# Node stage of a graph-gated expert layer: the head product with its weights held in four column groups

## The chip, the cores and the metric

The kernel runs on one core of a Trainium2 chip. The metric is the device time of one execution in microseconds (us), shown as the median of several runs. Five engines work side by side, each in the order of its own program, and meet through semaphores: TensorE (PE, matrix products; its weight loads are listed as PEld), VectorE (DVE), ScalarE (ACT), GpSimd (POOL) and SyncE (SP, which issues transfers).

## The reference, cut to what matters

A two-layer network on 8192 tokens (8 x 32 x 32) of 256 channels. Layer 0 is attention and then a gated expert block; layer 1 is a quantised 3x3 convolution and then another gated expert block. Both expert blocks contain the stage that is changed:

```python
t = t + ffn(layernorm(t), W_gat, att_src, att_dst, ..., edge_index)
# inside ffn, x_flat = layernorm(t), M = 8192 tokens
h     = (x_flat @ W_gat).reshape(M, HEADS, NUM_EXPERTS)   # 16 columns
a_src = (h * att_src).sum(-1)                             # 4 columns
a_dst = (h * att_dst).sum(-1)                             # 4 columns
e     = leaky_relu(a_src[src] + a_dst[dst], 0.2)          # per edge, softmax over edges
...                                                       # gates from the aggregated messages
out   = sum_e gate_e * (gelu(x @ W1[e] + b1[e]) @ W2[e] + b2[e])
```

The stage needs, for every token, 24 numbers: 16 of h, 4 of a_src, 4 of a_dst. The kernel folds the two attention vectors into the weight matrix, so all 24 come from one product of the normalised tokens (256 channels) with a 256 x 24 matrix `wg`.

## The kernel before

The program runs attention, expert block 0, convolution, expert block 1 one after the other. Each expert block is built by `ffn_layer`. Its first part, the node stage, loops over NBLK = 16 blocks of MT = 512 tokens; a block is MTT = 4 tiles of 128 tokens. The 256 channels are KK = 2 halves of 128.

For block b the engines do the following.

- DVE: `moments(b)` (mean and variance), `scan(b)` (work on a slice of the edge list that has nothing to do with tokens), `normal(b)` (waits for the square root from ACT, takes the reciprocal, line 1464, and writes the normalised tokens `xn`, line 1468), then `drain(b-1)` (copies the head results of the block before out of PSUM, lines 1475 and 1476).
- PE: `turned(b)` waits for `xn` and turns it into channel-major order by 8 transpositions (line 1176, into `ps_r`); then `pre(PRE_NODES[b])`; then `heads(b)` (line 1187, into `ps_h`).
- ACT: the square root `sd` of block b (line 1380), two copies of the turned block out of PSUM to `xnT` (line 1386), the store of `xnT`, then `pre(PRE_NODES[b])`, its own half of the expert work.

`heads(b)` in the kernel before: for each of 4 token tiles and 2 channel halves, the 128 x 128 tokens are loaded as weights and the 24 columns of `wg` stream past. The result lies with tokens on partitions, as `drain` wants it.

`pre(n)` is filler. The experts' products (`up`, line 1128, then GELU on ACT, line 1333, then `down`, line 1139) are a long list of units that may run at any time before the end of the block, and `pre(n)` issues the next n units on PE and on ACT. A unit on PE is one `up` (2 products of 512 columns) and four `down` products of the pair before (none in the first four units, which have no pair before). A unit on ACT is one GELU and, in every second unit, a copy out of PSUM (line 1347, none for the first pair) and a fill of PSUM with the bias (line 1358). How many units each block gets is written out by hand:

```python
PRE_NODES = (0, 0, 0, 1, 1, 1, 2, 2, 2, 2, 2, 2, 2, 2, 2, 2)

for b in range(NBLK):          # PE
    turned(b)
    pre(PRE_NODES[b])
    heads(b)
```

So blocks 0 to 2 have no filler, 3 to 5 one unit, 6 to 15 two. After block 15 PE goes on with more units, and DVE, after `drain(15)`, with the sorting of the edge lists.

In fp32 every product of PE shows in the trace as two records (a weight load and a product each), and a transposition as one.

Of the kernel before, what the change touches and what calls it, by code (L numbers as in the profile page):

```python
# [10 lines left out]
ACT = mybir.ActivationFunctionType  # L11
# [6 lines left out]
P = 128  # L18
TPB = L // P
NT = M // P  # L20
KK = C // P
# [631 lines left out]
GH, GE = 4, 4  # L653
GF = GH * GE
HSW = GF + GH
SUMW = GH + GF
ROWW = GH + SUMW
NE = 1048576
# [28 lines left out]
MTT = MT // P  # L687
# [9 lines left out]
PRE_NODES = (0, 0, 0, 1, 1, 1, 2, 2, 2, 2, 2, 2, 2, 2, 2, 2)  # L697
# [8 lines left out]
def ffn_layer(nc, tag, x_in, x_out, w, consts, tT, ys, hs_rows, found, more, spots):  # L706

    with ExitStack() as ctx:
        semaphores = Semaphores(nc, ctx)

        def sem(name):
            return semaphores.new(f"{tag}_s_{name}")
# [6 lines left out]
        sb = tensors(ctx)  # L719
        ident = sb("ident", [P, P])  # L720
# [4 lines left out]
        places = sb("places", [P, JT], F16)  # L725
        iota = sb("iota", [P, P], BF16)
        part = sb("part", [P, 3])
        wg = sb("wg", [P, KK, GF + 2 * GH])
        a_s = sb("a_s", [P, GF])
        a_d = sb("a_d", [P, GF])  # L730
        vec = sb("vec", [P, 3, GF])
# [28 lines left out]
        with ExitStack() as loaded:  # L760
            sb = tensors(loaded)
            src = sb("src", [P, 2, ECH], I32)
            dst = sb("dst", [P, 2, ECH], I32)
        sb = tensors(ctx)
# [11 lines left out]
        with ExitStack() as el:  # L776
            sb = tensors(el)
            key = sb("key", [P, EC])
            fa = sb("fa", [P, ECH])
            fb = sb("fb", [P, ECH])  # L780
            ia = sb("ia", [P, ECH], I32)
            ib = sb("ib", [P, ECH], I32)
            ic = sb("ic", [P, ECH], I32)
            picked = sb("picked", [P, LROUNDS * LC])
            m128 = sb("m128", [P, LC])
            lo = sb("lo", [P, RC, 2], BF16)
            hi = sb("hi", [P, RC, 2], BF16)
            cand = sb("cand", [P, RC])
            late = sb("late", [P, LATE * RC])
            segs = sb("segs", [P, EC // SEG])  # L790
            lsegs = sb("lsegs", [P, EC // LSEG])
            zero = sb("zero", [P, P], BF16)
            nodes = ExitStack()
            sb = tensors(nodes)
            xt = sb("xt", [P, 2, MTT, C])
            xn = sb("xn", [P, 2, MTT, C])
            xnT = sb("xnT", [P, 2, KK, MT])
            stats = sb("stats", [P, MTT, 6])
            mv = sb("mv", [P, MTT, 2])
            ve = sb("ve", [P, MTT])  # L800
            sd = sb("sd", [P, MTT])
            rstd = sb("rstd", [P, MTT])
            tmp = sb("tmp", [P, MTT, GF])
            with ExitStack() as coded:
                code = tensors(coded)("code", [P, EC], I32)
            with ExitStack() as sorted_:
                sb = tensors(sorted_)
                g = sb("g", [P, JT, HSW])
                raw = sb("raw", [P, JT], I32)
                order = sb("order", [P, JT], I32)  # L810
                i_src = sb("i_src", [P, JT], I32)
                cf = sb("cf", [P, JT])
                cb = sb("cb", [P, JT], BF16)
                keep = sb("keep", [P, 2, JT])
                ge = sb("ge", [P, NT + 1])
                has = sb("has", [P, NT])
                at_row = sb("at_row", [P, 2, NT])
                i_row = sb("i_row", [P, 2, 2, NT], I32)
                work = sb("work", [P, NT // 2, JT], BF16)
                slot_of = sb("slot_of", [P, 2, JT])  # L820
            nodes.close()
            with ExitStack() as hots:
                sb = tensors(hots)
                one_lo = sb("one_lo", [P, 2, HIST, P], BF16)
                one_hi = sb("one_hi", [P, 2, HIST, NT], BF16)

        with ExitStack() as em:
            sb = tensors(em)
# [36 lines left out]
        def bank(name):  # L865
# [5 lines left out]
        ps_h, ps_c = bank("ph"), bank("pc")  # L871
        iota_ps = ps_c[:, 0:P]
        sums = late[:, 0:2 * P]
        h_node = ps_h[:, 0:MTT * (GF + 2 * GH)].rearrange("p (t f) -> p t f", f=GF + 2 * GH)
        hist = ps_h[:, 0:2 * P]
        turned_hist = ps_h[:, 2 * P:2 * P + NT]
        rank = ps_r[0][:, 0:RANK * P].rearrange("p (a b) -> p a b", b=P)
# [5 lines left out]
        s_ve, s_sd, s_xn, s_tr, s_xnT, s_h, s_hsb, s_hs, s_free = (  # L883
            sem(k) for k in ("ve", "sd", "xn", "tr", "xnT", "h", "hsb", "hs", "free"))
        s_tot, s_top, s_one, s_hist, s_round, s_loop, s_own, s_all, s_nums, s_m8, s_more, s_list0 = (
            sem(k) for k in ("tot", "top", "one", "hist", "round", "loop", "own", "all", "nums", "m8", "more", "list0"))
        s_m128, s_rest, s_wx = sem("m128"), sem("rest"), sem("wx")
        s_w = sem("w")
        s_summed, s_counted = sem("summed"), sem("counted")
        s_t = [sem("t0"), sem("t1")]  # L890
        s_y = [sem(f"y{k}") for k in range(YB)]
# [212 lines left out]
        def _(pe):  # L1104
# [52 lines left out]
            def pre(n):  # L1157
                experts(n, 0, PRE_PAIRS)
# [6 lines left out]
            for d in ps_d:  # L1165
                for c in range(4):
                    ins = pe.matmul(d[:, P * c:P * c + P], blank[:, :], blank[:, :], start=(c == 0), stop=(c == 3), skip_group_check=True)
# [10 lines left out]

            def heads(b):
                pe.wait_ge(s_xnT, 2 * b + 2)  # L1180
                if b >= 1:
                    pe.wait_ge(s_hsb, b)
                else:
                    pe.wait_ge(s_wx, 1)
                for t in range(MTT):
                    for c in range(KK):
                        ins = pe.matmul(h_node[:, t, :], xnT[:, b % 2, c, P * t:P * t + P], wg[:, c, :],
                                        start=(c == 0), stop=(c == KK - 1))
                ins.then_inc(s_h, 1)

            for b in range(NBLK):
                turned(b)
                pre(PRE_NODES[b])
                heads(b)

            def chunk(q, width, one_at):
                pe.wait_ge(s_one, one_at)
# [52 lines left out]
            def unit_products(x, n):  # L1250
                each = IDX // RANK
                with pe.Fori(0, n) as i:
                    for h in range(each):
# [17 lines left out]
                      skip_group_check=True)  # L1271
# [15 lines left out]
            with pe.Fori(0, n) as i:  # L1287
                chunk(0, 16, i + (CHUNKS1 + 1))
            pe.matmul(hist.rearrange("p (k j) -> p k j", k=2), zero[:, :], spread(zero[:, :], 2, P), start=False, stop=True,
                      skip_group_check=True).then_inc(s_loop, 1)  # L1290
            pe.wait_ge(s_summed, 1)
            for k in range(2):
                ins = pe.matmul(turned_hist, sums[:, P * k:P * k + P], ident[:, NT * k:NT * k + NT], start=(k == 0), stop=(k == 1),
                                skip_group_check=True)
# [18 lines left out]
        def _(act):  # L1313
# [58 lines left out]
            def pre(n):  # L1372
                experts(n, 0, PRE_PAIRS)
# [3 lines left out]
            for b in range(NBLK):  # L1377
                s = b % 2
                act.wait_ge(s_ve, b + 1)
                act.activation(sd[:, :], ve[:, :], ACT.Sqrt).then_inc(s_sd, 1)  # L1380
                act.wait_ge(s_tr, b + 1)
                if b >= 2:
                    act.wait_ge(s_h, b - 1)
                    act.wait_ge(s_tT[s], 16 * (b // 2))
                for c in range(KK):
                    act.activation(xnT[:, s, c, :], ps_r[c][:, :], ACT.Copy).then_inc(s_xnT, 1)
                act.wait_ge(s_xnT, 2 * b + 2)
                act.dma_start(tT[b, :, :, :].rearrange("p k l -> p (k l)"),
                              xnT[:, s, :, :].rearrange("p k l -> p (k l)")).then_inc(s_tT[s], 16)
                if b == 2:  # L1390
                    for k in range(2):
                        act.wait_ge(s_tT[k], 16)
                        load_tokens(k)
                pre(PRE_NODES[b])
            pre(PRE_LISTS)
            pre(HALVES0 // 2)
            pre(PRE_UNIT)
# [36 lines left out]
        def _(dve):  # L1434
            steps = [0]

            def then(ins):
                steps[0] += 1
                ins.then_inc(s_vec, 1)
                dve.wait_ge(s_vec, steps[0])  # L1440
# [57 lines left out]
            dve.wait_ge(s_mem, 1)  # L1498
            dve.wait_ge(s_const, CONSTS)
            then(dve.tensor_copy(iota_ps, iota[:, :]))  # L1500
            for k, by in enumerate((a_s, a_d)):
                then(dve.tensor_tensor(tmp[:, 0:KK, :], wg[:, :, 0:GF], by[:, :].unsqueeze(1).to_broadcast([P, KK, GF]), ALU.mult))
                then(dve.tensor_reduce(wg[:, :, GF + GH * k:GF + GH * k + GH], tmp[:, 0:KK, :].rearrange("p t (h e) -> p t h e", e=GE),
                                       AX.X, ALU.add))
# [289 lines left out]
            with dve.Fori(0, n) as m:  # L1794
# [19 lines left out]
                for k in range(SPOTS):  # L1814
                    ins = dve.tensor_tensor(owned[:, k, :, :], spot[:, k, :, :], own[:, :, k].unsqueeze(2).to_broadcast([P, JT, GH]), ALU.mult)
# [17 lines left out]
                for h in range(GH):  # L1833
                    ins = dve.tensor_tensor(pay[:, GE * h:GE * h + GE, :], g[:, :, GE * h:GE * h + GE].rearrange("p j e -> p e j"),
                                            xe[:, 1, h:h + 1, :].to_broadcast([P, GE, JT]), ALU.mult)
# [3 lines left out]
                for k in range(GF):  # L1839
                    ins = dve.tensor_tensor_scan(rows[:, :, 2 * GH + k], fac[:, k // GE, :], pay[:, k, :], 0.0, ALU.mult, ALU.add)  # L1840
# [20 lines left out]
                for h in range(GH):  # L1861
                    cols = slice(GH + GE * h, GH + GE * h + GE)
                    dve.tensor_tensor(state[:, :, cols], state[:, :, cols], ye[:, 0, :, h:h + 1].to_broadcast([P, NT, GE]), ALU.mult)
                    ins = dve.tensor_tensor(sum2[:, :, cols], last[:, GE * h:GE * h + GE].unsqueeze(1).to_broadcast([P, NT, GE]),
                                            ye[:, 1, :, h:h + 1].to_broadcast([P, NT, GE]), ALU.mult)
# [16 lines left out]
                for h in range(GH):  # L1882
                    cols = slice(GH + GE * h, GH + GE * h + GE)
                    dve.tensor_tensor(state[:, :, cols], state[:, :, cols], ye[:, 0, :, h:h + 1].to_broadcast([P, NT, GE]), ALU.mult)
                    ins = dve.tensor_tensor(sum2[:, :, cols], res[:, :, GH + GH + GE * h:GH + GH + GE * h + GE],
                                            ye[:, 1, :, h:h + 1].to_broadcast([P, NT, GE]), ALU.mult)
# [61 lines left out]
            for i, (kind, t) in enumerate(TAIL_ORDER):  # L1948
                if kind == "stored":
                    b = t % 3  # L1950
# [325 lines left out]
```

## Time and profile before

| what | value |
|---|---|
| median of 3 runs | 4097.9 us (4090.67 to 4099.19) |
| the profiled execution, its own time | 4094.64 us |
| span from first to last instruction in its profile | 4092.9 us |
| PE busy | 3513.5 us, 86% |
| DVE busy | 2885.9 us, 71% |
| ACT busy | 1489.9 us, 36% |
| mean granted clock of PE | 0.935 of full speed |

The span is cut by stage: attention up to about 1255 us, expert block 0 with its node stage at 1264 to 1429 us, the convolution, and expert block 1 with its node stage at 2807 to 2972 us. Busy shares are means over stages with different limits, so what the change is worth has to be read inside the node stage.

### The profile page before, as it was taken

How to read it: one execution, taken by the hardware profiler on the slowest of the kernel's cores; microseconds unless marked ns; L12 is line 12 of the kernel's file. 1: busy time of each engine (PE TensorE's matmuls, PEld its weight loads, DVE VectorE, ACT ScalarE, POOL GpSimd, SP SyncE). 2: the span in 40 equal slices, each digit the busy share in tenths (PEclk: the TensorE clock that was granted, in tenths of full speed). 3: DMA queues.
4: the chain of work that ended last, by engine and by line, in shares of the span. 5: the costliest groups of instructions: out<-in, count | busy, mean ns of one | idle time of the engine just before them, and what ended most of it. 6: DMA issues, size and time to landing. Idle time of an engine off the chain costs nothing. (4 is left out here: it accounts for less than half of the span.)

```text
span 4092.9 us, 49913 instructions
## 1 busy us (share of the span) xinstructions
PE 3513.5 (86%) x16818; PEld 2016.4 (49%) x16818; DVE 2885.9 (71%) x6290; ACT 1489.9 (36%) x2073; POOL 1616.9 (40%) x1146
## 2 busy tenths in 40 slices
PE   4999999999985999969878987585999969878987
PEld 2233333333324765646555654464665646555655
DVE  2676676676666798797779336876788797778337
ACT  2565565555552632212223321231632212223321
POOL 2776676666770000058863401000000048872500
PEclk9999999999995999989989998786999989989999
DMA  3000000010005410001121347215410001122337
GB/s 145 11 22 11 32 32 13 20 32 22 11 21 200 163 53 27 32 22 41 32 62 56 138 147 280 78 64 199 174 48 32 32 22 36 37 42 70 138 133 273
DMA packets 151250, 307.24 MB, mean 75 GB/s; under 512 B 24932, under 2 KB 107492, under 8 KB 145892
## 3 DMA queue, kind: packets, MB, share of 16 engines
q1 hardware_dynamic: 100516, 186.28, 12.7%
q10 hardware_dynamic: 25920, 94.38, 6.0%
q0 software_dynamic: 24576, 23.41, 3.3%
q8 instruction: 149, 2.44, 0.3%
q14 instruction: 89, 0.73, 0.1%
HBM read 186.18 MB, written 117.83 MB: 74 GB/s over the span
## 5 line engine op out<-in xcount | busy, mean ns | idle before, releaser
L1128 PE MATMUL l_pu<-l_tt,l_w 128*128 128x512 f32 x2048 | 1005.3, 612 | 52.7 <-ACT l_hid L1333 38.9
L1139 PE MATMUL l_pd<-l_w,l_hid 128*128 128x256 f32 x4096 | 985.2, 383 | 12.2 <-ACT l_hid L1333 12.2
L1139 PEld LDWEIGHTS l_pd<-l_w,l_hid 128*128 128x128 f32 x4096 | 782.2, 193 | 310.9 <-issue 226.7
L1333 ACT ACTIVATE l_hid<-l_pu,l_b 128x512 f32<-128x512 f32 x512 | 349.9, 687 | 1177.7 <-PE l_pu L1128 1170.1
L389 DVE TENSOR_TENSOR at_pr<-at_ps,at_decay 128x1024 f32<-128x1024 f32 x512 | 600.7, 1215 | 179.7 <-PE at_ps L503 178.7
L307 ACT ACTIVATE at_ab<-at_pr 128x1024 f32<-128x1024 f32 x512 | 537.1, 1055 | 435.6 <-DVE at_pr L389 392.1
L258 POOL TENSOR_TENSOR at_ab<-at_ab 128x1024 f32<-128x1024 f32 x256 | 601.2, 2372 | 176.8 <-ACT at_ab L307 176.8
L1128 PEld LDWEIGHTS l_pu<-l_tt,l_w 128*128 128x128 f32 x2048 | 388.4, 196 | 322.7 <-issue 300.4
L1073 POOL DMA_INDIRECT l_g<-hs_rows,l_i_src x336 | 409.6, 1219 | 102.5 <-issue 102.5
L1066 POOL DMA_INDIRECT spots<-l_ad,l_i_row x128 | 160.4, 1253 | 608.2 <-DVEq L1731 569.8
L503 PE MATMUL at_ps<-at_qr,at_kr 32*128 32x512 f32 x2048 | 348.9, 643 | 13.9 <-issue 8.9
L1199 PE MATMUL l_ph<-l_one_lo,l_one_hi 128*128 128x256 bf16 x1104 | 137.3, 281 | 172.1 <-DVE l_one_hi L1525 172.1
L522 PE MATMUL at_ps_av<-at_pr,at_v 128*32 128x512 f32 x2048 | 277.0, 608 | 6.9 <-ACT at_o L315 5.1
L1525 DVE TENSOR_TENSOR l_one_lo<-l_iota,l_lo 128x4096 bf16<-128x4096 bf16 (+1 forms) x72 | 158.1, 2196 | 123.8 <-PE l_ph L1199 123.1
L542 PE MATMUL at_ps<-at_xnT,at_wt 128*128 128x512 f32 x512 | 239.0, 610 | 6.8 <-DVE at_t L410 4.1
L1347 ACT ACTIVATE l_yst<-l_pd 128x512 f32<-128x512 f32 x224 | 133.8, 597 | 249.9 <-PE l_pd L1139 249.9
L503 PEld LDWEIGHTS at_ps<-at_qr,at_kr 32*128 32x128 f32 x2048 | 106.7, 184 | 234.0 <-issue 168.0
L1358 ACT ACTIVATE l_pd<-l_b 128x512 f32<-128x512 f32 x256 | 153.9, 601 | 168.9 <-DVEq L1967 114.6
L1199 PEld LDWEIGHTS l_ph<-l_one_lo,l_one_hi 128*128 128x128 bf16 x1104 | 106.3, 100 | 202.6 <-DVE l_one_hi L1525 187.9
L1954 DVE SCALAR_TENSOR_TENSOR l_xo<-l_yb,l_gates,l_xo 128x256 f32<-128x256 f32 x448 | 187.3, 480 | 15.5 <-DMA l_yb<-ys 7.9
L1082 POOL DMA_INDIRECT l_res<-found,l_i_row x128 | 122.7, 958 | 180.1 <-DMA found<-l_rows 141.7
L542 PEld LDWEIGHTS at_ps<-at_xnT,at_wt 128*128 128x128 f32 x512 | 92.9, 191 | 153.7 <-issue 125.6
(362 smaller groups left out, 4169.2 us busy)
## 6 DMA issues: line engine op xcount, KB each, us to landing
ys<-l_yst ACTq DMA_DIRECT2D x112, 512.0 KB, 2.7
l_yb<-ys SPq DMA_DIRECT2D x28, 2048.0 KB, 10.1
l_tt<-tT ACTq DMA_DIRECT2D x36, 512.0 KB, 3.4
at_xt<-in_x SPq DMA_DIRECT2D x16, 1024.0 KB, 5.3
l_xt<-x SPq DMA_DIRECT2D x32, 512.0 KB, 4.1
tT<-l_xnT ACTq DMA_DIRECT2D x32, 512.0 KB, 4.6
l_xo<-x SPq DMA_DIRECT2D x28, 512.0 KB, 4.9
x<-at_xt SPq DMA_DIRECT2D x8, 1024.0 KB, 4.3
```

The costliest lines, as they stand in the source:

```text
L258: pool.tensor_tensor(size(2 * k, p), size(2 * k, p), size(2 * k + 1, p), ALU.add).then_inc(s_sum, 1)
L307: act.activation(size(n // 2, n % 2), pr[:, n % 4, :, :], ACT.Abs).then_inc(s_a, 1)
L389: dve.tensor_tensor(pr[:, n % 4, :, :], ps[slot("s", n)][:, :, :], decay[:, h:h + 2, first:first + HALF], ALU.mult).then_inc(s_ring[slot(" ...
L503: ins = pe.matmul(ps[slot("s", n)][:, jj, :], kr[rows, hq, P * kb:P * kb + P], qr[rows, hq, HALF * qn:HALF * qn + HALF], start=True, stop= ...
L522: ins = pe.matmul(ps_av[KD * j:KD * j + KD, :], v[:, kb, KD * h:KD * h + KD], pr[:, (2 * u + j // 2) % 4, j % 2, :], start=(kb == 0), stop ...
L542: ins = pe.matmul(ps[slot(what, i)][:, s, :], wt[:, 2 * (i // 2) + s, k, P * hq:P * hq + P], xnT[:, k, HALF * (i % 2):HALF * (i % 2) + HAL ...
L1073: pool.indirect_dma_start(g[:, j, :], None, hs_rows[:, :], bass.IndirectOffsetOnAxis(ap=i_src[:, j:j + 1].bitcast(U32), axis=0)).then_inc( ...
L1128: ins = pe.matmul(ps_u[q % 2][:, :], w1[:, e, c, P * q:P * q + P], tt[:, s, c, :], start=(c == 0), stop=(c == KK - 1))
L1139: ins = pe.matmul(ps_d[r // 2][:, C * (r % 2):C * (r % 2) + C], hid[:, k % 2, c, P * r:P * r + P], w2[:, k % GE, c, :], start=False, stop= ...
L1199: ins = pe.matmul(hist, one_hi[:, q % 2, j:j + 2, :].rearrange("p a b -> p (a b)"), one_lo[:, q % 2, j:j + 2, :].rearrange("p a b -> p (a ...
L1333: act.activation(hid[:, k % 2, q, :], ps_u[q % 2][:, :], ACT.Gelu, bias=b1[:, k % GE, q:q + 1]).then_inc(s_act, 1)
L1954: ins = dve.scalar_tensor_tensor(xo[:, b, r, :], yb[:, b, MTT * q + r, :], gates[:, MTT * t + r, q:q + 1], xo[:, b, r, :], ALU.mult, ALU.add)
```

## The change

The head product is turned round. Now `wg`, padded with zeros from 24 to 32 columns (`HEADS`), is the stationary operand, and 128 tokens stream past it. A 32-column weight fills a quarter of the PE array's columns; the four token tiles of a block go to the four quarters (`tile_position=(0, 32*t)`). The result `h_cols` has head columns on partitions, 32 per token tile, so it must be turned back: ACT copies it from PSUM to `hT`, and PE turns all four tiles with one 128 x 128 transposition into `ps_h`, where `drain` reads as before with a row pitch of 32 instead of 24.

The order within a block changes too. Before: `turned`, all filler units, `heads`. After: `turned`, all filler units but one, `heads`, the last filler unit, `heads_by_row`. ACT's copy to `hT` has the same place in its program: all units but one, the copy, the last unit.

```diff
+HEADS = P // 4
-        wg = sb("wg", [P, KK, GF + 2 * GH])
+        wg = sb("wg", [P, KK, HEADS])
+            hT = sb("hT", [P, P])
-        h_node = ps_h[:, 0:MTT * (GF + 2 * GH)].rearrange("p (t f) -> p t f", f=GF + 2 * GH)
+        h_node = ps_h[:, 0:MTT * HEADS].rearrange("p (t f) -> p t f", f=HEADS)
+        h_cols = ps_c[:, P:2 * P]
+        s_hT, s_hTs = sem("hT"), sem("hTs")
             def heads(b):
                 pe.wait_ge(s_xnT, 2 * b + 2)
+                if b == 0:
+                    pe.wait_ge(s_wx, 1)
+                for c in range(KK):
+                    for t in range(MTT):
+                        ins = pe.matmul(h_cols[HEADS * t:HEADS * t + HEADS, :], wg[:, c, :], xnT[:, b % 2, c, P * t:P * t + P],
+                                        start=(c == 0), stop=(c == KK - 1), tile_position=(0, HEADS * t), skip_group_check=True)
+                ins.then_inc(s_hT, 1)
+
+            def heads_by_row(b):
+                pe.wait_ge(s_hTs, b + 1)
                 if b >= 1:
                     pe.wait_ge(s_hsb, b)
-                else:
-                    pe.wait_ge(s_wx, 1)
-                for t in range(MTT):
-                    for c in range(KK):
-                        ins = pe.matmul(h_node[:, t, :], xnT[:, b % 2, c, P * t:P * t + P], wg[:, c, :],
-                                        start=(c == 0), stop=(c == KK - 1))
-                ins.then_inc(s_h, 1)
+                pe.transpose(ps_h[:, 0:P], hT[:, :], ident[:, :]).then_inc(s_h, 1)
 
             for b in range(NBLK):
                 turned(b)
-                pre(PRE_NODES[b])
+                pre(max(PRE_NODES[b] - 1, 0))
                 heads(b)
+                pre(min(PRE_NODES[b], 1))
+                heads_by_row(b)
...
# ACT, at the end of its block
-                pre(PRE_NODES[b])
+                pre(max(PRE_NODES[b] - 1, 0))
+                act.wait_ge(s_hT, b + 1)
+                act.activation(hT[:, :], h_cols, ACT.Copy).then_inc(s_hTs, 1)
+                pre(min(PRE_NODES[b], 1))
...
# DVE, once per layer before wg is completed
+            then(dve.memset(wg[:, :, GF + 2 * GH:HEADS], 0.0))
```

## Rows read from the trace of the kernel before

**Rows 1.** Windows from one `turned` to the next; busy time (instructions) by engine, PE clock.

```profile
core 0: us, PE busy (x) PEld busy (x) DVE busy (x) ACT busy (x) POOL busy (x), PEclk, DMA share, GB/s
1291.28:1300.23 8.95, 5.57 (x25) 5.05 (x25) 8.45 (x30) 1.29 (x3) 0.77 (x1) 0.50 0.85 278
1300.23:1309.18 8.95, 6.27 (x29) 4.66 (x29) 8.45 (x30) 4.54 (x6) 0.75 (x1) 0.69 0.57 201
1309.18:1318.81 9.63, 6.91 (x28) 4.85 (x29) 8.45 (x30) 5.04 (x7) 0.75 (x1) 0.68 0.46 168
1318.81:1328.12 9.31, 7.21 (x29) 5.04 (x29) 8.46 (x30) 4.55 (x6) 0.75 (x1) 0.68 0.49 175
1338.04:1429.20 91.16, 87.16 (x433) 65.40 (x434) 67.79 (x234) 56.21 (x79) 6.77 (x9) 1.00 0.48 166
```

**Rows 2.** Chain that ended last, one two-unit block of layer 1: start, us, what.

```profile
2901.18 1.09 PE l_pr L1176 x8
2902.27 1.72 PE l_pu L1128 x4
2903.99 1.73 PE l_pd L1139 x8
2905.72 1.73 PE l_pu L1128 x4
...
2908.18 1.28 ACT L1380
...
2909.92 1.39 DVE l_xn L1468 x4
...
2911.36 0.66 PE l_pr L1176 x4
```

**Rows 3.** Timeline of that block: start, us, engine, instruction, idle before and its releaser.

```profile
2907.47 0.69 ACT L1333 ACTIVATE l_hid<-l_pu,l_b 128x512 f32<-128x512 f32 x1 [0.48 <-PE l_pu L1128]
...
2911.36 1.09 PE L1176 MATMUL l_pr<-l_ident,l_xn 128*128 128x128 f32 x8 [0.50 <-DVE l_xn L1468]
```

**Rows 4.** Chain that ended last, a one-unit block of layer 1 (block 4).

```profile
2851.78 1.97 PE l_pr L1176 x8
2853.75 3.37 PE l_pu L1128 x4
...
2857.73 0.59 ACT l_pd L1358
```

**Rows 5.** Timeline of a block without filler, layer 1 (block 1, and the start of block 2).

```profile
2828.07 3.61 PE L1187 MATMUL l_ph<-l_wg,l_xnT 128*128 128x24 f32 x16 [1.18 <-ACT l_xnT L1386]
2828.42 0.20 ACT L1380 ACTIVATE l_sd<-l_ve 128x4 f32<-128x4 f32 x1 [0.40 <-ACT l_xnT L1386]
2832.22 0.18 DVE L1464 RECIPROCAL l_rstd<-l_sd 128x4 f32<-128x4 f32 x1
2833.87 1.97 PE L1176 MATMUL l_pr<-l_ident,l_xn 128*128 128x128 f32 x8 [2.20 <-DVE l_xn L1468]
```

**Rows 6.** Timeline of attention, PE and PEld: four-column-group products, then full-array transpositions.

```profile
304.81 1.07 PE L522 MATMUL at_ps_av<-at_pr,at_v 128*32 128x512 f32 x8
305.80 1.09 PE L604 MATMUL at_ps<-at_ident,at_xn 128*128 128x128 f32 x8
...
304.81 0.16 PEld L522 LDWEIGHTS at_ps_av<-at_pr,at_v 128*32 128x32 f32 x8 [0.76 <-issue]
```

**Rows 7.** Windows of 1 us around the end of block 4, layer 0, and inside block 5.

```profile
1316.00:1317.00 1.00, 0.09 (x1) 0.00 (x0) 0.33 (x1) 0.99 (x2) 0.00 (x0) 1.00 0.00 0
1317.00:1318.00 1.00, 0.00 (x0) 0.00 (x0) 0.80 (x3) 0.13 (x1) 0.00 (x0) 0.75 0.00 0
...
1324.00:1325.00 1.00, 1.00 (x10) 1.00 (x8) 0.96 (x5) 0.75 (x2) 0.00 (x0) 0.83 0.76 303
```

**Rows 8.** Chain that ended last, end of the node stage of layer 1.

```profile
2970.24 1.71 PE l_ph L1187 x16
...
2971.97 0.24 DVE l_hs L1475
...
2973.96 9.60 DVE l_picked L1558 x16
```

**Rows 9.** Instruction groups of ACT in layer 1's node stage: busy us, mean ns, idle before.

```profile
L1386 ACT ACTIVATE l_xnT<-l_pr 128x512 f32<-128x512 f32 x32 | 17.4, 594 | 63.5 <-PE l_pr L1176 63.5
...
L1380 ACT ACTIVATE l_sd<-l_ve 128x4 f32<-128x4 f32 x16 | 3.3, 205 | 2.7 <-issue 1.7 <-ACT l_xnT L1386 0.8
```

**Rows 10.** Instruction groups of DVE while it completes `wg`, layer 0.

```profile
L1503 DVE TENSOR_REDUCE l_wg<-l_tmp 128x8 f32<-128x32 f32 x2 | 0.4, 186 | 0.1
```

## The prediction

> **What bounds the kernel now.** PE is busy 86% of the whole span, but that is a mean over stages, so I went to the node stage. I first cut it into windows from one `turned` to the next [rows 1]. The reader is to see three kinds of block. Without filler the period is 8.95 us and DVE is busy 8.45 of it: DVE sets the pace. With one unit it is 8.95, 9.63 and 9.31 us for blocks 3, 4 and 5. With two units (blocks 7 to 15, 91.16 us in all, the last of them a little shorter than the rest) it is 10.2 us, with DVE busy only 7.5 us per block.
>
> Then I read the chain of waits for a two-unit block [rows 2], to see what closes the loop. It goes `turned` 1.09 us, `up` 1.72, `down` 1.73, `up` 1.73, then ACT's GELU of that second `up`, the table load for the square root 1.28, the root, DVE's reciprocal and `normal` 1.39, and the next `turned`. 2901.18 to 2911.36 is 10.18 us. The head products are not in it: before, they run after both units, while ACT and DVE are working on the next block's `xn`. The timeline confirms both ends of that [rows 3]: ACT's second GELU stood idle 0.48 us for `up`, and PE, even with the head products done, stood idle 0.50 us until `xn` came. From the end of the second `up` (2905.72 + 1.73 = 2907.45) to the next `turned` is 3.91 us, the tail of the loop. A one-unit block closes in the same way [rows 4]: `turned` 1.97, `up` 3.37 at the slow clock, GELU, then in block 4 also a fill of 0.59.
>
> **The change part by part.** It takes 16 short records per block off the end of PE's block, where they cost nothing in blocks 3 to 14, and puts a shorter head product inside the loop, ahead of the last `up`, for which the GELU waits. So I count what is put in, not what PE saves.
>
> *One head product, H.* The trace has no product with 32-column weights and 128 moving columns. Nearest are attention's four-group products [rows 6]: eight records of 512 columns, and the full-array transpositions that come next start 0.99 us after them. One record of 512 columns costs 0.43 us (`up` is four in 1.73 [rows 2]); two passes in each of four groups at once are 0.86, so 0.13 is change-over. Here each group has four records of 128 columns, 0.108 each: 0.43 + 0.13 = 0.56 us is the lower end. The upper end is no overlap at all: twice a `turned` of eight 128-column records, 2.2 us. I take 0.75, close to the attention row, with something for the smaller records and for going back to the full array; 1.1 at the slow clock.
>
> A rule bears on this. In attention eight weight loads are through in 0.16 us from the start [rows 6], though the products of the first round run 0.43 us, so later loads went in under running products that use the same rows of the array. The Trainium skill (TensorE: Matmul & The Clock Gate, section Part 3: Packing small matmuls — row/col tiling) says that a load overlaps running products only if its row group differs, which it does not here, and gives a load about columns/1.2 ns, 27 ns for 32 columns. By it twelve loads would stand in line, an estimate of 0.32 us more per head product and 6 us more in all; the trace disagrees, and I leave it out.
>
> *Blocks 0 to 2: 0.* `heads` starts 3.15 us after `turned` (1.97 + 1.18 idle), as before, and the root now waits for it and for ACT's copy. The copy of 128 columns lies between 205 ns for 4 and 594 ns for 512 columns [rows 9], so 0.3 us. The root would end some 1.6 us after `heads` starts; DVE asks for it only 4.15 us after (2832.22 against 2828.07 [rows 5]). DVE's own work hides it. If the groups didn't overlap and it took the old 3.61 us, the cover would be just used up.
>
> *Blocks 3 to 5: +6.2 us per layer.* Here `heads` comes ahead of the only `up`, and it needs `xnT`, so PE now stands still for ACT's two copies. `up` no longer starts behind `turned` but at 3.15 + 1.1 = 4.25 us. At the slow clock throughout it would end at 4.25 + 3.4 = 7.65, at the fast one at 5.97. Before, the clock rose in the course of these blocks (0.83 mean in the microsecond from 1324 [rows 7], 5 us into block 5); after a later start I take 7.3. With the tail of 3.9, or 4.4 where the fill is (block 4), the periods are 11.2, 11.7 and 11.2 against 8.95, 9.63 and 9.31: 2.25 + 2.05 + 1.9 = 6.2. The bounds are 2.2 (fast `up`) and 7.2.
>
> *Blocks 6 to 14: +7.0 us per layer.* H stands between the first unit and the second `up`; nine blocks by 0.75, and 0.25 more in block 6, whose clock is still slow. ACT's copy costs nothing: it falls in the 0.48 us that ACT waits, which H makes longer; without that cover it would add at most 0.3 a block. `heads_by_row` is one transposition, ahead of an idle PE. Bounds: 9 x 0.56 = 5.0 and 9 x 1.0 = 9.0; with no overlap 20.
>
> *Block 15: -0.65 us per layer.* Here DVE waits for the head results to begin sorting, and the 1.71 us of the old product are on the chain [rows 8]. In their place stand H and the last transposition with its way through PE, 0.75 + 0.3. Bounds: -0.9 and 0.
>
> *The extra memset: +0.2 us per layer*, by the reduction of 128 x 8 beside it at 186 ns [rows 10], on DVE's start. Bounds 0 and 0.3.
>
> *After the node stage: nothing added or given back.* PE's next units and DVE's sorting both start off the end of block 15 [rows 8], so both move by the same amount.
>
> Sum: 0.2 + 6.2 + 7.0 - 0.65 = 12.75 us per layer, 25.5 for two. Against the profiled execution, 4094.64 us, that is 4120; the median lies 3.3 us higher, so **4123 us**. The lower bounds give 2 x (2.2 + 5.0 - 0.9) = +12.6, or 4110; the upper ones 2 x (0.3 + 7.2 + 9.0) = +33, or 4131.
>
> **Rivals.** *The clock is lost in the two-unit blocks.* In blocks 7 to 15 the granted clock was 1.00 of full (2.4 GHz) all through [rows 1], with 0.5 us of idle per block [rows 3]. Now the tail of 3.91 us covers only `down` 1.73 and one transposition, so PE stands idle some 2.0 us. In the one-unit blocks the clock fell to 0.50 (1.2 GHz) within about 1.5 us of the last product [rows 7]. Against it: there, sparse head products of 24 columns came ahead of the idle time, here dense `down` products. If it falls, `turned` goes from 1.09 to 1.97 and the first `up` from 1.72 to 3.37, 2.5 us at most; I take 2.0 as the clock rises on the way. Nine blocks in two layers: +36, 4159 us; less if some blocks keep it.
>
> *The groups don't overlap.* H is 2.2 (3.6 slow): +7.5 in blocks 3 to 5, +13 in 6 to 14, +1.45 in 15 per layer, so 4167 us. Against it: attention's rows.
>
> *The loop is PE's, and PE's saving counts (faster).* PE was busy 9.6 of 10.2 us per two-unit block, and if its own work set the period, it would fall to DVE's 8.95: -1.2 us x 10 x 2, 4073 us. It decides only if the second GELU is not held by `up`. Against it: the 0.50 us of idle PE per block, and a chain without head products. The Trainium skill (TensorEngine Tiling (Array Packing), section Performance Considerations) advises just this swap for a moving side of at most 32 columns, for up to 4x. By that rule this case has the gain; the trace agrees that the product gets cheaper, not that its place was a cost.
>
> *The delay is swallowed later.* The time stays within 8 us of 4098. Against it: the chain passes from block 15 into the sorting without a gap.
>
> **How the numbers follow.** Forecast 64%, clock lost in most blocks 22%, no overlap 5%, swallowed 5%, faster 4%. The forecast's own range is 4110 to 4131. The 8-in-10 range takes in the lost clock but not the last three: 4109 to 4160. What a measurement of this kernel can tell from no change is about 0.2%, 8 us. All of the forecast, the lost clock and the missing overlap lie above that: slower 0.91, same 0.05, faster 0.04.
>
> **What would show it.** In the changed profile: `heads` in the chain of two-unit blocks between `down` and the second `up`, with a period of 10.9 us; periods over 11 us in blocks 3 to 5, with PE idle for `xnT` ahead of `heads`; four-group records overlapping to about 0.75 us in all; PE idle about 2 us ahead of each `turned`. The prediction is wrong if two-unit blocks are shorter than 10.2 us, or if PE's clock in them is 0.50 for long, when the time is nearer to 4160.

## The result, and the profile after

The changed kernel is slower: 4137.55 us (median of 4 runs, 4133.87 to 4140.53) against 4095.61 us (4090.67 to 4099.19) for the kernel before beside it, a ratio of 1.0103 with the interval 1.0085 to 1.012. The profiled execution spans 4135.8 us, 42.9 more than before. The forecast was 4123 with a range to 4160, so sign and range hold, but the forecast's own range, 4110 to 4131, does not: the time lies between the forecast (clock kept) and the first rival (clock lost in most two-unit blocks), and the range held only because it took that rival in.

Nearly all of the 42.9 us is in the two node stages. From the first `turned` to `drain(15)` layer 0 took 176.36 us where it took 155.36, and layer 1 176.73 where it took 155.53: 42.2 together. What lies outside adds up to 0.7: the node stage began 6.1 later (1279.95 against 1273.84; over the profiles of all runs of this study it begins anywhere from 1273.2 to 1281.4), the stretch between the two node stages was 4.1 shorter and the tail 1.3 shorter.

The windows from one `turned` to the next, layer 0 of the changed kernel, answer to [rows 1]: blocks 3, 4, 5 and 6, then block 8, block 9, and blocks 7 to 15 together.

```profile
core 0: us, PE busy (x) PEld busy (x) DVE busy (x) ACT busy (x) POOL busy (x), PEclk, DMA share, GB/s
1306.35:1317.44 11.09, 6.10 (x30) 3.45 (x30) 8.46 (x30) 4.82 (x7) 0.75 (x1) 0.65 0.45 155
1317.44:1329.79 12.35, 6.98 (x30) 3.57 (x30) 8.45 (x30) 5.31 (x8) 0.75 (x1) 0.64 0.37 132
1329.79:1341.10 11.31, 6.32 (x29) 3.49 (x29) 8.45 (x30) 4.82 (x7) 0.75 (x1) 0.65 0.39 143
1341.10:1353.03 11.93, 9.84 (x42) 5.59 (x42) 8.46 (x30) 5.92 (x9) 0.75 (x1) 0.76 0.38 136
...
1365.66:1376.62 10.96, 8.87 (x50) 5.75 (x50) 8.46 (x30) 6.62 (x10) 0.75 (x1) 1.00 0.59 197
1376.62:1389.26 12.64, 10.55 (x49) 6.41 (x49) 8.45 (x30) 6.62 (x10) 0.75 (x1) 0.86 0.36 128
...
1353.03:1456.30 103.27, 86.56 (x442) 54.81 (x443) 67.84 (x234) 58.09 (x88) 6.75 (x9) 0.93 0.42 147
```

The reader is to see three things. In blocks 3 to 5 the period is over 11 us while PE is busy only 6 to 7 of it: PE stands still, and DVE, busy 8.5 us of it, waits too. In a two-unit block at the full clock (block 8) the period is 10.96 instead of 10.18 although PE has less to do than before. And there are now two kinds of two-unit block: block 9 took 12.64, with the granted clock at 0.86. Blocks 7, 9, 11 and 14 are of the slow kind, in both layers the same four; before, the clock was 1.00 in all of them.

The chain of waits of the changed kernel, layer 1, answers to [rows 2]: first a two-unit block at the full clock, then the start of one that lost it.

```profile
2983.66 1.09 PE l_pr L1180 x8
2984.75 1.72 PE l_pu L1132 x4
2986.47 1.73 PE l_pd L1143 x8
2988.20 0.57 PE l_pc L1189 x16
2988.77 1.93 PE l_pu L1132 x4
...
2991.43 1.28 ACT L1390
...
2993.17 1.39 DVE l_xn L1481 x4
...
2994.61 1.29 PE l_pr L1180 x8
2995.90 3.21 PE l_pu L1132 x4
2999.11 1.73 PE l_pd L1143 x8
3000.84 0.57 PE l_pc L1189 x16
3001.41 1.93 PE l_pu L1132 x4
```

The head product (L1189) stands in the chain between `down` and the second `up`. It costs 0.57 itself and makes the `up` behind it 0.20 longer (1.93 for 1.73): 0.77 in all. The rest of the chain, from ACT's GELU to the next `turned`, is as long as before. In the second block `turned` took 1.29 and the first `up` 3.21 instead of 1.72; by `down` the clock was back.

A one-unit block of layer 1 in the same chain (block 4) answers to [rows 4].

```profile
2877.12 1.98 PE l_pr L1180 x8
...
2879.13 1.09 ACT l_xnT L1396 x2
...
2880.27 1.08 PE l_pc L1189 x16
2881.35 3.73 PE l_pu L1132 x4
...
2885.68 0.59 ACT l_pd L1368
```

ACT's two copies to `xnT` are in the chain now. Before, `up` started right behind `turned`; now it starts 2.25 us later, behind the copies and the head product, and at the slow clock.

The timeline of the changed kernel, block 8 of layer 0 (start, us, engine, instruction, idle ahead of it and its releaser), and windows of 1 us around the start of block 9:

```profile
1370.13 0.64 PE L1189 MATMUL l_pc<-l_xnT,l_wg 128*32 128x128 f32 x16
...
1371.78 0.26 ACT L1406 ACTIVATE l_hT<-l_pc 128x128 f32<-128x128 f32 x1
...
1372.73 0.69 ACT L1343 ACTIVATE l_hid<-l_pu,l_b 128x512 f32<-128x512 f32 x1 [0.69 <-PE l_pu L1132]
...
1376.62 1.22 PE L1180 MATMUL l_pr<-l_ident,l_xn 128*128 128x128 f32 x8 [2.09 <-DVE l_xn L1481]
```

```profile
1375.50:1376.50 1.00, 0.00 (x0) 0.00 (x0) 1.00 (x5) 0.00 (x0) 0.00 (x0) 1.00 0.00 0
1376.50:1377.50 1.00, 0.88 (x8) 0.89 (x9) 0.85 (x5) 0.00 (x0) 0.36 (x1) 0.98 0.00 0
1377.50:1378.50 1.00, 1.00 (x4) 0.48 (x3) 0.97 (x5) 0.63 (x2) 0.39 (x1) 0.50 0.28 89
...
1380.50:1381.50 1.00, 1.00 (x4) 0.52 (x4) 1.00 (x4) 0.47 (x2) 0.00 (x0) 0.82 1.08 406
```

PE idle ahead of `turned` went from 0.50 [rows 3] to 2.09 us. ACT still waits for the second `up` (0.69) after its copy to `hT` (0.26), so that copy is hidden. After the idle time the clock was still granted in full while `turned` began; 1 us later it was 0.50, the 1.2 GHz level, and 3 us after that it came back to full (a mean of 0.82 in that microsecond).

### The profile page after: what moved, and what is told of

The parts are those of the page before. It is cut to its first block and busy times, and to the rows that moved or that the text cites. A ratio compares the mean times of both kernels' runs of the same rounds, so it can differ in the third digit from the quotient of the medians.

```text
span 4135.8 us, 50011 instructions
## 1 busy us (share of the span) xinstructions
PE 3495.7 (85%) x16850; PEld 1966.4 (48%) x16850; DVE 2887.6 (70%) x6292; ACT 1496.6 (36%) x2105; POOL 1612.5 (39%) x1146
## 5 line engine op out<-in xcount | busy, mean ns | idle before, releaser
L1132 PE MATMUL l_pu<-l_tt,l_w 128*128 128x512 f32 x2048 | 1021.4, 620 | 55.0 <-ACT l_hid L1343 41.3
L1049 POOL DMA_DIRECT2D hs_rows<-l_hs x32 | 24.5, 764 | 377.9 <-DVEq L1490 377.9
```

What stands on the lines that cost most here:

```text
L1132: ins = pe.matmul(ps_u[q % 2][:, :], w1[:, e, c, P * q:P * q + P], tt[:, s, c, :], start=(c == 0), stop=(c == KK - 1))
```

## The experiments

Ratios are to runs of the kernel before on the same chip, made beside them. Two theories stand against each other for the whole loss. By the first, the new **place** costs (a head product ahead of the last `up`, and an idle tail behind it that can cost the clock). By the second, the new **form** costs (narrow weights, a copy and a transposition more). Both parts can be had alone.

**e1: the place alone.** The kernel before, with its old product put where the change puts the new one; only PE's order is touched.

```diff
-                pre(PRE_NODES[b])
+                pre(max(PRE_NODES[b] - 1, 0))
                 heads(b)
+                pre(min(PRE_NODES[b], 1))
```

> The kernel before with the order of the changed one alone: the old head product (tokens as weights, 24 columns streaming) comes ahead of the last filler unit on PE; ACT, DVE and the product itself are as before. Theory (the place costs, not the new form): the product is now in the loop that ends in the square root. Blocks 6 to 14 grow by its 1.75 us or more, blocks 3 to 5 by some 4 to 5 us each (the wait for xnT, then 3.6 us of product at the slow clock), block 15 by nothing: 27 to 31 us per layer, and some blocks lose the clock as in the changed kernel: 4150 to 4185 us. Rival (the new form costs: change-over of the array, ACT's copy, the extra transposition): no ACT copy and no column groups here, so about 4096.

Measured: 4178.0 us (4174.99 to 4182.61) against 4097.53, ratio 1.0197 (1.0183 to 1.0211). Its windows, layer 0: block 7, then blocks 8 to 14 together.

```profile
1357.03:1368.99 11.96, 9.77 (x48) 7.09 (x48) 8.45 (x30) 6.32 (x9) 0.75 (x1) 1.00 0.40 136
1368.99:1464.60 95.61, 80.21 (x336) 55.60 (x336) 59.20 (x204) 45.01 (x63) 5.25 (x7) 0.88 0.38 135
```

At the full clock a block is 1.78 longer than before (11.96 for 10.18), about the product's own duration; the seven that follow take 13.66 each because they all lose the clock. The order alone makes the kernel slower, and by nearly twice as much as the whole change (80 us against 42).

**e2: the form alone.** The changed kernel with `heads` and `heads_by_row` behind all units, as before, and ACT's copy moved into the next block.

```diff
# PE
-                pre(max(PRE_NODES[b] - 1, 0))
+                pre(PRE_NODES[b])
                 heads(b)
-                pre(min(PRE_NODES[b], 1))
                 heads_by_row(b)
# ACT: behind root(b); for the last block, behind the loop
+                if b >= 1:
+                    by_column(b - 1)       # the copy to hT
```

> The changed kernel with its new head product put back behind all filler units, and ACT's copy of it moved behind the next block's square root, so that neither is in the loop. Theory (the place costs): two-unit blocks take 10.2 us again and one-unit blocks 8.95 to 9.7; total 4090 to 4100, up to 10 more if the 1.1 us that PE now idles per block costs the clock. Rival (the form costs): stays at 4120 to 4138.

Measured: 4093.45 us (4087.02 to 4099.5), ratio 0.9992 (0.9983 to 1.0001): no change that can be told. Its windows, layer 0, blocks 7 to 14 together:

```profile
1336.94:1418.38 81.44, 71.06 (x392) 46.61 (x392) 67.65 (x233) 53.59 (x80) 6.00 (x8) 1.00 0.52 179
```

81.44 / 8 = 10.18 us a block, as before the change, at the full clock. PE now waits 0.90 ahead of `turned` instead of 0.50, and 0.40 more for ACT's copy ahead of `heads_by_row`: the cheaper product turned into idle time of PE, and into nothing else. So the form costs nothing and, in the old order, gives nothing; the place is the whole loss.

**e3, e4, e5: the loop opened.** The chain closes through ACT: the square root of block b + 1 stands behind the last GELU of block b. If that is what makes the place cost, then taking the root ahead of the units should take the cost away, and let the saving count. The same edit of ACT's program was made on the changed kernel (e3), on the kernel before (e4) and on e2 (e5).

```diff
+            root(0)                 # wait for the variance, Sqrt into sd
             for b in range(NBLK):
-                root(b)
...
+                if b + 1 < NBLK:
+                    root(b + 1)
                 pre(...)
```

> The changed kernel with one edit on ACT: the square root of block b+1 comes ahead of block b's filler units instead of behind them. If the loop through ACT's last GELU and the root is what makes the place of the head product cost, the place stops mattering: PE needs some 8.7 us per two-unit block, DVE 8.95, so all blocks run at 8.95 to 9.1, 11 us per layer less than before: 4072 to 4078. Rival (something else in the new order holds the blocks, ACT's copy or the order of the units): 4096 to 4137.

> The kernel before with the same edit on ACT (the root of block b+1 ahead of block b's units). The loop is open, and PE with the old product needs 9.7 us per two-unit block: these fall from 10.2 to 9.7, one-unit blocks to 8.95, some 5 us per layer: 4085. Against the changed kernel with the same edit this shows what the shorter product is worth once its place is free: about 11 us. Rival (the loop isn't closed by the root): no change, 4096.

> The run with the head product behind all units (e2_form_alone) with the early square root as well. PE now waits at the end of every block for ACT's copy of the product it has only just made, some 0.4 us, where the changed order hides the copy behind the last unit. PE's block is then about 9.2 us against 9.0 with the changed order and the early root: 4068 to 4075, 2 to 8 us more than that run's 4066. Rival (the split of the units is worth nothing even with the loop open): 4066 or less.

Measured: e3 4065.96 us (4063.7 to 4069.08), ratio 0.9925 (0.9911 to 0.9938); e4 4085.43 (4082.19 to 4088.2), ratio 0.9971 (0.9961 to 0.9982); e5 4077.09 (4075.12 to 4079.96) against 4096.8, ratio 0.9955 (0.9941 to 0.9968). Windows of blocks 7 to 14, layer 0, of e3, e4 and e5 in this order:

```profile
1338.02:1410.30 72.28, 70.89 (x394) 45.96 (x392) 68.08 (x233) 51.23 (x80) 6.00 (x8) 1.00 0.60 201
```

```profile
1344.96:1421.62 76.66, 76.66 (x386) 57.05 (x386) 68.42 (x232) 49.91 (x72) 6.00 (x8) 1.00 0.57 190
```

```profile
1343.35:1417.70 74.35, 70.86 (x393) 46.11 (x393) 68.38 (x232) 52.13 (x80) 6.00 (x8) 1.00 0.56 196
```

In e4 PE is busy 76.66 of 76.66 us: the loop is open, and PE itself is the bound, at 9.58 a block. In e3, with the cheaper product, the block is 9.04; PE is busy 8.86 of it, but in every second block it still waits up to 0.5 for DVE, which sets the 8.95 of the blocks without filler. So the change that cost 42 us is a gain once the loop is open: e3 is 19.5 us faster than e4. That is more than the 11 expected; the node stages differ by 13.0 of it (143.41 and 143.44 against 149.96 and 149.91), and in the two profiled executions 5.6 more lie ahead of the node stage, in attention, which neither edit touches. That e3 came out some 6 us below its expectation stays open for the same reason. In e5 the product is behind all units, and now it is this place that costs. One line of its timeline shows why:

```profile
1352.24 0.33 PE L1197 MATMUL l_ph<-l_ident,l_hT 128*128 128x128 f32 x1 [0.40 <-ACT l_hT L1389]
```

PE waits 0.40 in each block for ACT's copy, with nothing between `heads` and `heads_by_row` to fill it. e5 came out 2 us above its expectation; of the 11 us between it and e3 the two node stages have 6.6, and 4.5 lie ahead of them again. The change's split, one unit between the two, is right in an open loop and wrong in a closed one.

**e6: the idle tail filled.** This tells the two costs of the place apart: the added 0.77, and the clock. In two-unit blocks but the last, four products of 256 columns into an unused part of PSUM follow `heads_by_row`; their results go nowhere.

```diff
                 heads_by_row(b)
+                if PRE_NODES[b] == 2 and b + 1 < NBLK:
+                    for k in range(4):
+                        pe.matmul(ps_c[:, 2 * P:4 * P], ident[:, :], w1[:, 0, 0, 0:2 * P], start=True, stop=True, ...)
```

> The changed kernel with four more products of 256 columns, whose results nobody reads, put on PE behind the last transposition of each two-unit block, so that 1.7 of the 2.1 us of idle time ahead of the next turned block are filled. Theory (the clock falls because PE stands idle in the tail of the loop): blocks 7 to 14 all take 10.95 us, none 12.6; four times 1.68 us per layer come back, and up to 1 us in block 6: 4122 to 4126. Rival (the clock falls for another reason, the sparse head product or the transpositions): the 12.6 us blocks stay, 4137 or a little more.

Measured: 4122.77 us (4118.13 to 4127.93) against 4096.8, ratio 1.0066 (1.0052 to 1.008). Its windows, layer 0: block 7, then blocks 8 to 14.

```profile
1347.58:1358.53 10.95, 10.59 (x58) 7.18 (x58) 8.45 (x30) 6.61 (x10) 0.75 (x1) 1.00 0.45 150
1358.53:1435.18 76.65, 74.14 (x399) 50.27 (x399) 59.16 (x204) 46.33 (x70) 5.25 (x7) 1.00 0.47 169
```

PE is idle 0.36 ahead of `turned`, each of blocks 7 to 14 takes 10.95, their clock stays full, and the kernel is 15 us faster by doing more work. The idle tail cost that much through the clock. What is left, 4122.8, is the time forecast for a clock that is kept; that it fits to the microsecond is luck, for the two node stages of e6 grew by 29.7 us where the forecast had 25.5 (blocks 3 to 5 of layer 0 alone by 8.1), and some 4 us came back elsewhere.

**e7, e9, e10: do the four groups run at once?** e7 swaps the two loops, so that all records of one group come together. e9 sends all four tiles to group 0 and e10 to two groups in turn; in both, later tiles overwrite earlier ones (in a part of PSUM that DVE clears once per layer), so head results are lost, while the number and shape of the products stay.

```diff
# e7
-                for c in range(KK):
-                    for t in range(MTT):
+                for t in range(MTT):
+                    for c in range(KK):
# e9; e10 has HEADS * (t % 2) in place of HEADS * t
-    pe.matmul(h_cols[HEADS * t:HEADS * t + HEADS, :], ..., tile_position=(0, HEADS * t), ...)
+    pe.matmul(h_cols[0:HEADS, :], ..., tile_position=(0, 0), ...)
```

> The changed kernel with the two loops of the head product swapped: both channel halves of one column group follow each other, then the next group, so that fewer neighbouring records lie in different groups. If the groups' overlap is what makes the product short (16 records in 0.65 us), it grows to between 0.9 and 1.3 us and every block from 3 to 14 with it: 4144 to 4155. Rival (the records are short by themselves, overlap plays no part): 4137, as changed.

> The changed kernel with all four token tiles of the head product sent to the first column group, one over the other (the results of three tiles are lost, PSUM is cleared once before, everything else runs as in the changed kernel). Swapping the loops had left the product at 0.66 us. If the groups do run at once and only the order within them doesn't matter, one group has to take all 16 records in turn: at 0.108 us each 1.73 us instead of 0.65, 1.1 us more in every two-unit block (12.0 and 13.7 where the clock falls), 2 us more in one-unit blocks: 4160 to 4175. If a 32-column record of 128 columns takes 0.04 us by itself, nothing changes: 4137.

> The same with the four token tiles sent to two of the four column groups in turn (two tiles' results are lost). If groups run at once, the product takes half of what one group takes, some 0.9 us, and two-unit blocks with a fast clock 11.2 us; if a record is short by itself, 0.65 us and 10.95.

Measured: e7 4137.14 us (4134.18 to 4138.99) against 4096.8, ratio 1.0101 (1.0085 to 1.0116), as the changed kernel; e9 4181.97 (4178.13 to 4186.13), ratio 1.0209 (1.0192 to 1.0226); e10, one run, 4156.36 against 4098.87. The head product in their timelines at the full clock, e7, e9 and e10:

```profile
1368.88 0.66 PE L1189 MATMUL l_pc<-l_xnT,l_wg 128*32 128x128 f32 x16
```

```profile
1361.49 1.93 PE L1189 MATMUL l_pc<-l_xnT,l_wg 128*32 128x128 f32 x16
```

```profile
1360.60 1.07 PE L1189 MATMUL l_pc<-l_xnT,l_wg 128*32 128x128 f32 x16
```

One group 1.93 us, two 1.07, four 0.64 (the changed kernel's timeline above): the groups do run at once, 3.0 times as fast with four. The order of records does not matter, against my expectation for e7. e9 came out above its expectation: its block is 12.24 at the full clock, and six of blocks 7 to 14 lost the clock.

**e8: what the open loop still has room for.** e3 with two units instead of one in blocks 3 to 5.

```diff
-PRE_NODES = (0, 0, 0, 1, 1, 1, 2, 2, ...)
+PRE_NODES = (0, 0, 0, 2, 2, 2, 2, 2, ...)
```

> The changed kernel with the early root, and two units instead of one in blocks 3, 4 and 5. With the loop open these blocks have PE time to spare (6.2 of 8.96 us busy, part of it at the slow clock). The blocks grow to at most 9.3 us, and three units, 10 us of PE work per layer, leave the later stages; where PE sets the pace there it comes back: 4050 to 4066. Rival (later stages are held by DVE, or the slow clock stretches the blocks): 4066 to 4072.

Measured: 4060.7 us (4056.05 to 4062.4) against 4096.8, ratio 0.9909 (0.9894 to 0.9924), the lowest median of all and 5 us below e3's, though the two intervals overlap. Its blocks 3 to 5, layer 0:

```profile
1305.45:1332.32 26.87, 22.92 (x116) 12.69 (x116) 25.37 (x88) 16.07 (x26) 2.25 (x3) 0.88 0.54 189
```

26.87 / 3 = 8.96, the pace of DVE, with twice the filler. In layer 1 it was not quite free: block 5 took 10.11, and the two node stages together are 1.0 us longer than e3's. So what e8 gains lies behind them, where these units are no longer to be done; no run separates that gain further.

## Why the prediction was right, and where it was off

Layer 0, each term beside what the windows gave:

| term | predicted | measured |
|---|---|---|
| memset, start of the stage | +0.2 | +0.14 |
| blocks 0 to 2 | 0 | 0 (26.40 against 26.39) |
| blocks 3 to 5 | +6.2 | +6.9 |
| blocks 6 to 14, head product | 9 x 0.75 + 0.25 = 7.0 | 9 x 0.78 = 7.0 |
| blocks 7, 9, 11, 14, clock | 0 | 4 x 1.68 = 6.7 |
| block 6, the rest (slow clock) | in the 0.25 | +1.2 |
| block 15 | -0.65 | -0.83 |
| sum | 12.75 | 21.1 |

Without the first row the sum is 21.0, which is what layer 0 grew from its first `turned` to `drain(15)`. Layer 1 grew 21.2, with the clock lost in the same four blocks and 0.2 more in blocks 3 to 5.

**What failed: the clock.** The step is the choice to put the clock of blocks 7 to 14 at no cost, which went into the forecast with 64%; the rival that it is lost in most blocks had 22%. Half of the blocks lost it. The rival had the cause right: PE idle "some 2.0 us", measured 2.09, where the clock of before had stood at 1.00 through 0.50. It had the price a little high (2.0 a block; 12.64 - 10.96 = 1.68) and the number too high (nine; four of blocks 7 to 14, and block 6, whose clock was slow anyway). The argument against it, that dense `down` products ahead of the idle time would protect the clock, did not hold in half of the blocks. e6 closes the point: without the idle time the clock stays full in all of them. That some blocks might keep the clock was named but not priced, so the landing in the middle of the range is luck.

**Head product: right, and for the reason given.** 0.75 was taken, 0.77 is in the chain. The groups overlap (e9, e10); the change-over was put at 0.13, and the next `up` is 0.20 longer. Not all of that belongs to the narrow weights: behind the old product, in e1, the next `up` is longer too, by 0.10.

```profile
2972.65 1.70 PE l_ph L1187 x16
2974.34 1.82 PE l_pu L1128 x4
```

The prediction weighed a rule of the Trainium skill here (TensorE: Matmul & The Clock Gate, section Part 3: Packing small matmuls — row/col tiling): loads overlap running products only in another row group. The 16 loads of e9, e10 and the changed kernel all use the same rows, and the time still falls from 1.93 to 0.64; the trace disagrees with what the rule would make of it, and the sum was right to leave it out. The same section of the Trainium skill says that products start and end strictly in program order. In e7, where four records of one group come before the next group's, such an order would let the groups overlap only at their ends: four records are 0.43 us, so 4 x 0.43 less three overlaps of 0.11, an estimate of about 1.4 us. It measured 0.66, so the trace disagrees. Its single records say the same: the first four products of e7 start within 0.04 us, though all four are of one group by the program, and one group's products start 0.11 to 0.13 apart in e9. The trace doesn't name a record's group, so this is inferred from two runs.

**Blocks 3 to 5: right in kind, 0.7 short.** The chain is the predicted one (copies, product, `up`). The periods 11.09, 12.35 and 11.31 stand against 11.2, 11.7 and 11.2: the miss is in block 4, whose `up` ran at the slow clock throughout (3.73 with the change-over), where a rise half-way had been assumed for all three.

**No gain from PE's saving: right.** e2 shows it by itself: 10.18 us a block with the new product in the old place. The rival that the loop is PE's becomes true only once the root is moved (e4, PE busy throughout), and there the saving counts. One reading of the prediction is off here without changing its sum: DVE's 7.5 us per two-unit block is a mean that takes in block 15, where DVE is busy 0.18; in the blocks before it DVE is busy 8.45 of 10.18.

**Block 15, copy, memset: right.** The copy to `hT` took 0.26 (0.3 predicted) in ACT's idle time; the end of the stage became 0.83 shorter.

**Still open:** why just these four blocks lose the clock. The idle time is 2.09 us ahead of every `turned` from block 7 on, and from block 8 on the work in front of it is the same in each.

## What to carry to other kernels

Count what a cheaper operation is placed in front of before counting what it saves: here the same product gives nothing behind the last `up`, costs 42 us ahead of it, and is worth 19.5 us there (13.0 of them read in the node stages) once the chain through ACT's square root is opened. When a step shortens an engine's work without shortening the loop, it makes idle time, and that can cost TensorE its clock; price that for some of the blocks, not for all or none. Before tuning inside a loop, look for the one small instruction that closes it (a 0.2 us root with its table load of 1.28, queued behind a GELU) and try moving that first.

## What the runs showed of the hardware that was not expected

The clock fell after 2.09 us of idle PE and never after 0.90 (e2) or 0.36 (e6) in blocks 7 to 14, and in each kernel that lost it, the blocks that did were the same in both layers. Of those eight blocks in layer 0, 4 lost it in the changed kernel and in e7, 5 in e10, 6 in e9, all with 2.09 us of idle time, and 7 in e1 with 2.20. At the same idle time more blocks lost it the longer the head product was (0.64, 1.07 and 1.93 us); no run here shows why.

Sixteen records of 128 columns through 32-column weights took 0.64 us with four groups, whether neighbouring records were of different groups or of the same one (0.66 in e7).
